# Four edits in a five-part graph network kernel: slots two ahead, rows reloaded earlier, splits in another order, more buffers in the MLP

## The chip, the cores and the metric

One core of a Trainium2 chip runs one program. The metric is the device time of one execution in microseconds (us). The engines are TensorE (PE; its weight loads are PEld), VectorE (DVE), ScalarE (ACT), GpSimd (POOL) and SyncE (SP, which only issues transfers). They run side by side and wait for each other on semaphores.

## What is computed

A graph of 1250 nodes with 512 features and 20000 edges goes through four layers. Each is added to its input and normalised over the row. Cut to the core:

```python
x = _layernorm(x + L0(x))      # degree-weighted neighbour sum of x @ W.T + b
x = _layernorm(x + L1(x))      # 4 experts, 2 sage layers each; the 2 best per node, weighted by softmax
x = _layernorm(x + L2(x))      # layer_norm(x @ Ws.T + mean(x[src]) @ Wn.T + b) * gamma + beta
x = _layernorm(x + L3(x))      # edges, then an MLP
# L3:
msg = relu(x[src] + edge_attr @ W_edge + b_edge)
h = (1.0 + eps) * x + segment_sum(msg, dst, N)
h = gelu(layer_norm(h @ W1 + b1, g1, be1))
h = gelu(layer_norm(h @ W2 + b2, g2, be2))
h = layer_norm(x + h, gA, bA)
m = gelu(h @ M1) @ M2
return layer_norm(h + m, gB, bB)
```

## The kernel before

The nodes are padded to 10 tiles of 128 (NT = 10). Everything is fp32; a product takes three passes over a high part and a low part (fp32r), so most operands are split: ScalarE rounds the high part, VectorE (or GpSimd) subtracts it to get the low part. Each engine has its own program, written by hand in order; there is no scheduler. What an engine has in its queue ahead of an instruction delays it, whatever the instruction itself needs.

**Expert slots (layer 1, second sage layer).** Each node needs only 2 of 4 experts. Its (node, expert) pairs are packed into 23 slots of 128 rows. For a slot GpSimd gathers 128 rows of h (L797) and of the aggregate (L802) from DRAM into one buffer each, TensorE transposes both (`slot_transpose`, L2081 and L2086, 4 passes each), ScalarE and VectorE split them, TensorE makes the product (`slot_product`, L2113 to L2115, 24 passes, 12 for h and then 12 for the aggregate), VectorE adds the expert's bias (L1603), ScalarE applies relu and gate (L1074), GpSimd scatters the rows to DRAM (L791). In GpSimd's queue the scatter of slot s - 3 stands behind the gathers of slot s. A gather may leave when the transposes of the slot before have read the buffer. The routed weights (8 pieces of 1 MB) are loaded in part behind the last aggregate, into the place of what TensorE still reads until then; `routed_hi` and `routed_lo` split them.

**From slots to layer 2.** SyncE reloads the layer-1 rows (`x1_spill`) two tiles at a time and the two expert rows of each node (`rows_back`). VectorE adds them (`gated`, L1620, L1622) and takes statistics (L1627, L1629), GpSimd computes the shift and 1/std, ScalarE normalises (`x2_norm`, L1088) and rounds (`x2_hi`, L1093), VectorE subtracts (`x2_lo`, L1633). With each tile k done, TensorE adds its share to six aggregates (L2130). In ScalarE's queue the rounding of the two layer-2 weight matrices (L1100) stands behind tiles 3 and 6; they are loaded behind the last `rows_back`.

**Layer 2.** Per tile TensorE transposes (`l2_transpose`), ScalarE copies the two transposed rows out as high parts (`x_agg2_hi`, L1115, L1116), VectorE subtracts (`l2_split`, L1657, L1658), TensorE makes the product. VectorE adds the bias and takes statistics (`l2_bias_stats`, L1671 to L1676), scales (`l2_affine`, L1682 to L1693), ScalarE normalises again (`x3_norm`, L1121), VectorE adds the edge bias for the gather table (`table`, L1698). ScalarE's queue has x_agg2_hi(n) and then x3_norm(n - 2). The edge stage follows, paced by GpSimd's row gathers.

**MLP.** 20 rows of work for 10 tiles (first W1 and W2, then M1 and M2), one turn `nodes(q, at)` per row and engine. In turn q TensorE makes the up product of row q and the down product of row q - 2 (`down_product`, in bank 5). h0 of a tile needs its x3 row reloaded, scaled by ScalarE (L1172) and added by GpSimd (L873). The wide split of the hidden row (`s8_hi`, L1209; `s8_lo`, L1786) has one buffer, the statistics of the down product (`y_stats`, L1850) and the output (`y_out`, L1826 to L1861) have one row. In VectorE's turn y_stats(q - 2) stands ahead of s8_lo(q - 1).

## Time and profile before

| | us |
|---|---|
| runs (3), median | 1494.2 (1492.86 to 1496.19) |
| the profiled execution | 1494.62 |
| its span | 1492.9 |
| TensorE busy | 1369.9 (92%) |
| VectorE busy | 844.0 (57%) |
| ScalarE busy | 511.9 (34%) |
| GpSimd busy | 419.6 (28%) |

The stages in this profile, from the span's start: layer 0 and the aggregates up to some 235 us, the expert layers to 641, the slots to 797, the rows for layer 2 to 857, layer 2 to 956, edges to 1210, MLP to the end. Times in the rows are from the span's start. TensorE is the engine with the least idle time, so the waits of TensorE, and what ends them, are where to look.

### The profile page before, as it was taken

The page shows a single profiled execution, that of the slowest core. Times are in us where ns is not written, and L with a number is a line of the kernel's source. Part 1 is how long each engine was busy: PE and PEld are TensorE (multiplying, and loading weights), DVE is VectorE, ACT ScalarE, POOL GpSimd, SP SyncE. Part 2 cuts the span into 40 slices and gives each one's busy share as a digit, 9 for nine tenths or more (in the row PEclk, how much of TensorE's full clock was granted, in tenths as well). Part 3 has the DMA queues.
Part 4 walks back from the last instruction along what each step waited for, and adds up shares of the span by engine and source line. Part 5 has one row for each costly group of instructions (what it writes and reads, how often), then busy time and mean ns, then how long its engine had stood idle before and what let it go on. Part 6 is the DMA issues. An engine that isn't in the chain of part 4 may idle for free.

```text
span 1492.9 us, 18564 instructions
## 1 busy us (share of the span) xinstructions
PE 1369.9 (92%) x6325; PEld 1081.4 (72%) x6325; DVE 844.0 (57%) x1457; ACT 511.9 (34%) x859; POOL 419.6 (28%) x562
## 2 busy tenths in 40 slices
PE   6889999999999999979995698699999979999995
PEld 4668787888888888868884586466666657878884
DVE  7766534423514224332334548688898847996554
ACT  7860212322222222432332422245555433322210
POOL 1001100000031000134442212488888833432111
PEclk9999899999999999999997899899999989999997
DMA  3010101122221211653335301477777751100111
GB/s 115 1 70 31 71 29 59 57 85 78 90 87 44 92 58 50 226 192 118 121 124 203 132 15 71 140 252 247 251 245 248 233 174 36 43 22 22 47 46 43
DMA packets 61247, 159.12 MB, mean 107 GB/s; under 512 B 9456, under 2 KB 9968, under 8 KB 58480
## 3 DMA queue, kind: packets, MB, share of 16 engines
q1 hardware_dynamic: 42448, 98.75, 18.9%
q0 software_dynamic: 18720, 59.30, 12.5%
q8 instruction: 51, 0.84, 0.2%
q14 instruction: 28, 0.23, 0.0%
HBM read 120.45 MB, written 37.57 MB: 106 GB/s over the span
## 4 chain that ended last, share of the span: by engine, by line
PE 67%; DVE 10%; POOL 9%; DMA 8%; issue 4%; ACT 3%; DVEq 0%; POOLq 0%; ACTq 0%; SPq 0%
PE banks L2073 12%; PE banks L2049 10%; PE banks L2050 10%; PE banks L2051 10%; PE banks L2001 3%; PE banks L2037 3%; DMA gathered<-x_table,src_index 3%; POOL gathered L841 3%; POOL gathered_more L841 3%; PE banks L2113 3%; PE banks L2114 3%; PE banks L2115 3%; DMA gathered_more<-x_table,src_index 2%; POOL edge_attr_split L832 2%; DVE banks L1742 1%
## 5 line engine op out<-in xcount | busy, mean ns | idle before, releaser
L2073 PE MATMUL banks<-h_split,adj_src_dst 128*128 128x512 f32 x800 | 182.3, 390 | 0.0
L2073 PEld LDWEIGHTS banks<-h_split,adj_src_dst 128*128 128x128 f32 x800 | 150.2, 188 | 31.0
L2049 PE MATMUL banks<-w_first,x_agg_split 128*128 128x512 f32 x400 | 157.0, 392 | 1.8 <-DVE x_agg_split L1447 1.0
L2050 PE MATMUL banks<-w_first,x_agg_split 128*128 128x512 f32 x400 | 155.9, 390 | 0.0
L2051 PE MATMUL banks<-w_first,x_agg_split 128*128 128x512 f32 x400 | 155.9, 390 | 0.0
L2049 PE MATMUL banks<-w_hi,split 128*128 128x512 f32 x320 | 132.0, 413 | 11.0 <-DVE split L1786 5.9
L2050 PE MATMUL banks<-w_lo,split 128*128 128x512 f32 x320 | 127.3, 398 | 0.0
L2051 PE MATMUL banks<-w_hi,split 128*128 128x512 f32 x320 | 127.2, 398 | 0.0
L1464 DVE TENSOR_TENSOR h_nodes<-banks,bias_first 128x512 f32<-128x512 f32 x40 | 27.7, 692 | 133.6 <-PE banks L2051 133.6
L1161 ACT ACTIVATE messages<-banks 128x512 fp32r<-128x512 f32 x118 | 70.6, 598 | 80.3 <-DVE banks L1742 78.3
L782 POOL DMA_INDIRECT slot_table<-records,slot_of x20 | 20.1, 1007 | 274.0 <-DVE place_f L1550 239.8
L2215 PE MATMUL banks<-w_edge_split,edge_attr_split 128*128 128x512 f32 x157 | 79.8, 509 | 11.7 <-POOL edge_attr_split L832 11.6
L797 POOL DMA_INDIRECT slot_gathered<-h_rows,slot_records x23 | 24.1, 1046 | 234.2 <-DMA h_rows<-h_nodes 135.9
L2049 PEld LDWEIGHTS banks<-w_first,x_agg_split 128*128 128x128 f32 x400 | 75.1, 188 | 17.7 <-DVE x_agg_split L1658 1.3
L2051 PEld LDWEIGHTS banks<-w_first,x_agg_split 128*128 128x128 f32 x400 | 75.1, 188 | 15.8
L2050 PEld LDWEIGHTS banks<-w_first,x_agg_split 128*128 128x128 f32 x400 | 75.2, 188 | 15.1
L841 POOL DMA_INDIRECT gathered<-x_table,src_index x80 | 78.1, 977 | 24.7 <-issue 18.1
L1720 DVE SCALAR_TENSOR_TENSOR messages<-banks,messages 128x512 fp32r<-128x512 f32 x118 | 80.6, 683 | 0.6
L1024 ACT ACTIVATE h_split<-h_nodes 128x512 fp32r<-128x512 f32 x40 | 25.3, 632 | 162.0 <-DVE h_nodes L1464 162.0
L841 POOL DMA_INDIRECT gathered_more<-x_table,src_index x77 | 74.8, 971 | 20.7 <-issue 17.3
L2049 PEld LDWEIGHTS banks<-w_hi,split 128*128 128x128 f32 x320 | 61.5, 192 | 26.2 <-DVE split L1782 8.0
L2113 PE MATMUL banks<-w_routed,slot_split 128*128 x184 | 75.3, 409 | 4.3 <-DVE w_routed L1475 4.3
(293 smaller groups left out, 3038.0 us busy)
## 6 DMA issues: line engine op xcount, KB each, us to landing
h_rows<-h_nodes SPq DMA_DIRECT2D x40, 256.0 KB, 2.0
agg_rows<-agg_nodes SPq DMA_DIRECT2D x40, 256.0 KB, 2.0
edge_attr_raw<-in_edge_attr_dram SPq DMA_DIRECT2D x40, 256.0 KB, 2.7
w_stage<-in_w_dram SPq DMA_DIRECT2D x9, 1024.0 KB, 5.1
w_routed_raw<-in_w_dram SPq DMA_DIRECT2D x8, 1024.0 KB, 7.6
w_raw<-in_w_dram SPq DMA_DIRECT2D x32, 256.0 KB, 3.8
rows_back<-slot_outputs SPq DMA_DIRECT2D x10, 512.0 KB, 4.8
x_for_residual<-x_spill SPq DMA_DIRECT2D x20, 256.0 KB, 2.6
```

What stands on the lines that cost most here:

```text
L841: g.indirect_dma_start(gathered(t), None, x3_table[:, :], bass.IndirectOffsetOnAxis(ap=src_index[:, t:t + 1], axis=0)).then_inc(rows_gathe ...
L1161: nc.scalar.activation(to, psum_bank[r % 4], ACT.Relu).then_inc(message_hi, 1)
L1720: nc.vector.scalar_tensor_tensor(messages[:, at, 1], psum_bank[at], 0.0, messages[:, at, 0].bitcast(F32), ALU.max, ALU.subtract).then_inc( ...
L2001: nc.tensor.matmul(psum_bank[b], adj_dst_src[:, k, n * P:(n + 1) * P], g[:, k, :], start=k == 0 and g is g1_hi, stop=False)
L2037: last = nc.tensor.matmul(psum_bank[2 + n % 2], adj_src_dst[:, k, n * P:(n + 1) * P], g[:, k, :], start=k == 0 and g is g1_hi, stop=k == N ...
L2049: nc.tensor.matmul(out, xh[:, c], wh[:, k, :], start=start and k == 0, stop=False)
L2050: nc.tensor.matmul(out, xh[:, c], wl[:, k, :], start=False, stop=False)
L2051: last = nc.tensor.matmul(out, xl[:, c], wh[:, k, :], start=False, stop=stop and k == KT - 1)
L2073: last = nc.tensor.matmul(psum_bank[2 + m % 2], adj_src_dst[:, k, n * P:(n + 1) * P], h_split[:, half, k], start=k == 0 and half == 0, sto ...
L2113: nc.tensor.matmul(out_, slot_split[:, x, 0, c], hi, start=first and k == 0, stop=False)
L2114: nc.tensor.matmul(out_, slot_split[:, x, 0, c], lo, start=False, stop=False)
L2215: nc.tensor.matmul(psum_bank[r % 4], edge_attr_split[:, b, 0, c], w_edge_split[:, 0], start=True, stop=False)
```

## The change

- **Slots.** TensorE transposes slot 1 among the last aggregates, and slot s + 2 between the two halves of the product of slot s. The last routed weights are loaded without the wait for the stored aggregates, and their splits stand one slot earlier, two in slot 1. The bias rows are laid out in another order: two of them are loaded during the third expert, two after the weights.
- **Rows.** Rows 3 to 9 of layer 1 come back in one transfer once 10 slots are done, rows 0 to 2 behind the first two `rows_back`. The tiles are worked on in the order 3 to 9, 0, 1, 2 (`BACK`).
- **Layer-2 weights.** The two roundings stand behind all ten tiles.
- **Layer 2.** VectorE's split of tile n + 2 stands between `table` and `l2_affine` of tile n; the first multiply waits for the mean only.
- **MLP.** The x3 row of tile 1 has a buffer of its own and is loaded and scaled before the edge stage ends. Hidden row 18 has a split buffer and bank 6 of its own. In VectorE's turns 19 and 20 s8_lo stands ahead of y_stats. beta is added to the x3 row ahead (`x3_beta`), and `affine` adds that sum, so `y_out` has one pass less. First multiplies wait for the mean only.

The core of the diff, in the file's order: SyncE, then ScalarE, VectorE and TensorE.

```diff
+BACK = list(range(3, NT)) + [0, 1, 2]
+FREE_PLACE = (N_NODES + P - 1) // P
...
             sp.wait_ge(aggregated, A_EX + NE * NT)
             load_routed(5)
             load_routed(6)
+            load_routed(7)
...
+            sp.wait_ge(second_linear_done, FREE_PLACE)
+            sp.dma_start(x_nodes[:, 3:, :], x1_spill[:, 3:, :]).then_inc(x1_reloaded[0], 16)
             sp.wait_ge(second_linear_done, SLOTS)
-            reload_x1(0)
             sp.wait_ge(slot_out_stored, 16 * SLOTS)
...
+                if i == 1:
+                    sp.dma_start(x_nodes[:, 0:3, :], x1_spill[:, 0:3, :]).then_inc(x1_reloaded[1], 16)
...
             sp.dma_start(x3_for_h0[:], x3_spill[0]).then_inc(x3_for_h0_loaded, 16)
+            sp.dma_start(x3_second[:], x3_spill[1]).then_inc(x3_for_h0_loaded, 16)
...
-                if n >= 1:
+                if n >= 2:
                     sp.wait_ge(h0_ready, n)
                     sp.dma_start(x3_for_h0[:], x3_spill[n]).then_inc(x3_for_h0_loaded, 16)
                 if n == 0:
+                    sp.wait_ge(h0_ready, 1)
...
                 slot_hi(s_)
-                if s_ < 4:
-                    routed_hi(4 + s_)
+                if s_ == 1:
+                    routed_hi(5)
+                    routed_hi(6)
+                if s_ == 2:
+                    routed_hi(7)
                 slot_relu(s_ - 1)
...
-                if n in (3, 6):
-                    a.wait_ge(w2_loaded, 16)
-                    nc.scalar.copy(w_first[:, n // 6, 0], w2_raw[:, n // 6, 1]).then_inc(weights_hi, 1)
+            a.wait_ge(w2_loaded, 16)
+            for i in (0, 1):
+                nc.scalar.copy(w_first[:, i, 0], w2_raw[:, i, 1]).then_inc(weights_hi, 1)
...
-                need(a, second_linear_done, n, HT_MLP1)
-                nc.scalar.copy(split8[:, 0], psum_all[:, 1:3].rearrange("p a f -> p (a f)")).then_inc(hidden_hi, 1)
+                if at == 2 * NT - 2:
+                    a.wait_ge(y1_normed, NT)
+                else:
+                    need(a, second_linear_done, n - (at == 2 * NT - 1), HT_MLP1)
+                nc.scalar.copy(wide_split(at)[:, 0], psum_all[:, 1:3].rearrange("p a f -> p (a f)")).then_inc(hidden_hi, 1)
...
+            l2_split(0, 0)
+            l2_split(1, 1)
             for n in range(NT):
-                l2_split(n, n % 2)
-            l2_bias_stats(NT - 1, 1)
-            table(NT - 2)
-            l2_affine(NT - 1, 1)
+                l2_bias_stats(n, n % 2)
+                if n >= 1:
+                    table(n - 1)
+                if n + 2 < NT:
+                    l2_split(n + 2, n % 2)
+                l2_affine(n, n % 2)
             table(NT - 1)
...
+            def x3_beta(i):
+                need(v, x3_for_residual_loaded, 16 * (i + 1))
+                nc.vector.tensor_tensor(x3_for_residual[:], x3_for_residual[:], vectors2_last[:, 2], ALU.add).then_inc(normed, 1)
...
-                affine(i, vectors2_last[:, 1], vectors2_last[:, 2])
                 need(v, normed, i + 1)
-                need(v, x3_for_residual_loaded, 16 * (i + 1))
-                nc.vector.tensor_tensor(y2_or_y[:], y2_or_y[:], x3_for_residual[:], ALU.add).then_inc(residual_added, 1)
+                affine(i, vectors2_last[:, 1], x3_for_residual[:], residual_added)
...
+                if at in (2 * NT - 1, 2 * NT):
+                    s8_lo(q - 1, at - 1)
                 if at >= NT + 2:
-                    y_stats(q - 2)
-                if 1 <= at <= 2 * NT:
-                    s8_lo(q - 1)
+                    x3_beta(q - 2)
+                    y_stats(q - 2, at - 2)
+                if 1 <= at < 2 * NT - 1:
+                    s8_lo(q - 1, at - 1)
...
+                    if e + 1 == NE and n == 8:
+                        slot_transpose(1)
...
                     last.then_inc(slot_h_used if first else second_linear_done, 1)
+                    if first:
+                        between()
...
-                if s_ + 1 < SLOTS:
-                    slot_transpose(s_ + 1)
-                slot_product(s_, places)
+                slot_product(s_, places, lambda: slot_transpose(s_ + 2) if s_ + 2 < SLOTS else None)
...
-                    if q >= 3:
-                        pe.wait_ge(linear_biased, B_MLP1 + q - 2)
-                    down_product(0, 2 if q < NT + 2 else 6)
+                    if q >= 3 and q - 2 != 2 * NT - 2:
+                        pe.wait_ge(linear_biased, B_MLP1 + min(q, 2 * NT) - 2)
+                    down_product(0, 2 if q < NT + 2 else 6, q - 2)
```

TensorE, last expert's aggregates (120, 80 and so on are passes) into the first slot; the rows with slot_gathered are the transposes. Before:

```order
L2073 MATMUL banks<-h_split,adj_src_dst 128x512 x120
L2081 MATMUL banks<-ident,slot_gathered 128x128 x4
L2086 MATMUL banks<-ident,slot_gathered 128x128 x4
L2073 MATMUL banks<-h_split,adj_src_dst 128x512 x80
L2120 TENSOR_LOAD slot_place
L2120 ISA x2
L2120 TENSOR_LOAD slot_place
L2120 ISA x2
L2081 MATMUL banks<-ident,slot_gathered 128x128 x4
L2086 MATMUL banks<-ident,slot_gathered 128x128 x4
```

TensorE at the same place, now:

```order
L2105 MATMUL banks<-h_split,adj_src_dst 128x512 x120
L2113 MATMUL banks<-ident,slot_gathered 128x128 x4
L2118 MATMUL banks<-ident,slot_gathered 128x128 x4
L2105 MATMUL banks<-h_split,adj_src_dst 128x512 x60
L2113 MATMUL banks<-ident,slot_gathered 128x128 x4
L2118 MATMUL banks<-ident,slot_gathered 128x128 x4
L2105 MATMUL banks<-h_split,adj_src_dst 128x512 x20
```

The transposes of slot 1 moved ahead of the last 20 passes, and those of slot 2 are gone from the end of this stretch. They now stand inside the product of slot 0, between its h half (w_routed_153 here, its last three passes) and its aggregate half (w_routed_152):

```order
L2147 ISA
L2147 MATMUL banks<-w_routed_153,slot_split 128x512
L2148 ISA
L2148 MATMUL banks<-w_routed_153,slot_split 128x512
L2149 MATMUL banks<-w_routed_153,slot_split 128x512
L2113 MATMUL banks<-ident,slot_gathered 128x128 x4
L2118 MATMUL banks<-ident,slot_gathered 128x128 x4
L2147 ISA
L2147 MATMUL banks<-w_routed_152,slot_split 128x512
```

Every later product is cut in the same way by the transposes of the slot two ahead.

VectorE in layer 2, one tile from its bias add on; y_182 is the row with its bias, z_183 the row scaled, x_agg_split_0_179 the pair of split operands. Before:

```order
L1671 TENSOR_TENSOR y_182<-banks,bias_gamma_beta_181 128x512
L1673 BN_STATS bn_stats<-y_182 128x6
L1676 BN_AGGR bn_mean_var<-bn_stats 128x2
L1698 TENSOR_TENSOR table_rows<-x_nodes,b_edge 128x512
L1682 SCALAR_TENSOR_TENSOR z_183<-y_182,bn_mean_var,bias_gamma_beta_181 128x512
L1685 SCALAR_TENSOR_TENSOR z_183<-z_183,rstd,bias_gamma_beta_181 128x512
L1688 TENSOR_TENSOR z_183<-z_183,x_nodes 128x512
```

VectorE there now:

```order
L1690 TENSOR_TENSOR y_182<-banks,bias_gamma_beta_181 128x512
L1692 BN_STATS bn_stats<-y_182 128x6
L1695 BN_AGGR bn_mean_var<-bn_stats 128x2
L1718 TENSOR_TENSOR table_rows<-x_nodes,b_edge 128x512
L1682 TENSOR_TENSOR x_agg_split_0_179<-banks,x_agg_split_0_179 128x512
L1683 TENSOR_TENSOR x_agg_split_0_179<-banks,x_agg_split_0_179 128x512
L1701 SCALAR_TENSOR_TENSOR z_183<-y_182,bn_mean_var,bias_gamma_beta_181 128x512
L1705 SCALAR_TENSOR_TENSOR z_183<-z_183,rstd,bias_gamma_beta_181 128x512
```

The split (x_agg_split_0_179) moved from ahead of the bias add to between table_rows and the first multiply, and is that of the tile after next.

## Rows read from the trace of the kernel before

**Rows 1.** Waits of TensorE: engine, tile, line, whom for, total us, times, longest.

```profile
PE banks L2130 <- DVE g L1633: 26.6, 3, 15.2
PE banks L2049 <- DVE split L1786: 5.9, 2, 3.0
```

**Rows 2.** One line's instructions: min/median/max ns, first and last start, slot products.

```profile
L2113 PE MATMUL banks<-w_routed,slot_split x184: 387/390/789, 641.2 to 796.8; 128*128 x184
```

**Rows 3.** Chain that ended last, first slots: start, us, what.

```profile
642.56 8.40 DMA slot_gathered<-agg_rows,slot_records
...
678.23 0.44 PE banks L2081 x4
```

**Rows 4.** Timeline, first slots: start, us, engine, line, operation, idle time before it.

```profile
649.43 2.29 DVE L1475 TENSOR_TENSOR w_routed<-w_routed_raw,w_routed 128x2048 fp32r<-128x2048 f32 x1 [1.11 <-ACT w_routed L1038]
649.66 2.88 POOL L797 DMA_INDIRECT slot_gathered<-h_rows,slot_records  x1 [6.16 <-PE banks L2081]
```

**Rows 5.** Timeline, a slot in the middle: TensorE's transposes, GpSimd's gather and scatter.

```profile
697.07 0.60 PE L2081 MATMUL banks<-ident,slot_gathered 128*128 128x128 f32 x4
...
697.94 0.96 POOL L797 DMA_INDIRECT slot_gathered<-h_rows,slot_records  x1 [2.79 <-PE banks L2081]
...
700.49 1.00 POOL L791 DMA_INDIRECT slot_outputs<-slot_out,slot_records  x1 [0.33 <-ACT slot_out L1074]
...
703.40 0.60 PE L2081 MATMUL banks<-ident,slot_gathered 128*128 128x128 f32 x4
```

**Rows 6.** One line's instructions, landing: L797 (h), then L802 (aggregate), 23 each.

```profile
DMA to landing us min/median/max: 3.1/3.3/8.7
...
DMA to landing us min/median/max: 3.3/3.6/8.4
```

**Rows 7.** Chain that ended last, between slots and layer 2.

```profile
812.77 0.69 DVE gated L1620
...
819.84 0.70 DVE gated L1620
...
824.59 8.95 DMA w_raw<-in_w_dram
833.57 1.90 ACT w_first L1100
...
837.47 0.70 DVE gated L1620
```

**Rows 8.** Timeline of ScalarE behind the ten tiles.

```profile
855.00 2.42 ACT L1109 ACTIVATE agg_nodes<-banks,deg_inv 128x512 f32<-128x512 f32 x4 [1.51 <-PE banks L2130]
```

**Rows 9.** Timeline of VectorE and ScalarE in layer 2, one tile.

```profile
901.46 0.18 DVE L1693 BATCH_NORM_AGGREGATE outer_mean_var<-bn_stats 128x2 f32<-128x6 f32 x1
...
904.06 0.59 ACT L1115 CAST x_agg_split<-banks 128x512 fp32r<-128x512 f32 x1 [0.27 <-PE banks L2150]
...
905.79 0.75 DVE L1682 SCALAR_TENSOR_TENSOR z<-y,bn_mean_var,bias_gamma_beta 128x512 f32<-128x512 f32 x1 [0.70 <-POOL rstd L757]
...
908.93 0.18 DVE L1693 BATCH_NORM_AGGREGATE outer_mean_var<-bn_stats 128x2 f32<-128x6 f32 x1 [0.15 <-DVE bn_stats L1690]
...
910.45 0.81 ACT L1121 ACTIVATE x_nodes<-z,outer_shift,outer_rstd 128x512 f32<-128x512 f32 x1 [5.30 <-POOL outer_shift L827]
```

**Rows 10.** Chain that ended last, start of the MLP.

```profile
1220.85 5.99 DMA x_for_h<-x_spill
...
1229.78 1.30 DVE y_or_m L1804
```

**Rows 11.** Timeline of ScalarE and VectorE, end of the MLP.

```profile
1457.04 1.03 ACT L1219 ACTIVATE y_or_m<-banks 128x1024 f32<-128x1024 f32 x1 [8.03 <-PE banks L2265]
...
1461.38 1.19 DVE L1786 TENSOR_TENSOR split<-banks,split 128x1024 fp32r<-128x1024 f32 x1
...
1481.18 0.69 DVE L1850 TENSOR_TENSOR y_or_y<-banks,edge_sums 128x512 f32<-128x512 f32 x1 [2.74 <-PE banks L2051]
...
1488.11 0.55 DVE L1861 TENSOR_SCALAR out_tile<-y_or_y,outer_mean_var,outer_rstd 128x512 f32<-128x512 f32 x1 [0.93 <-POOL outer_rstd L763]
```

More of the change, by code:

```diff
@@ L872, in h0 @@
                 row = edge_sums[:, bass.ds(n, 1)].rearrange("p a f -> p (a f)")
-                g.tensor_tensor(row, x3_for_h0[:], row, ALU.add).then_inc(h0_ready, 1)
+                x3 = x3_second if isinstance(n, int) and n == 1 else x3_for_h0
+                g.tensor_tensor(row, x3[:], row, ALU.add).then_inc(h0_ready, 1)
             def last_w3_lo(q):
@@ L2130, in _ @@
                         last = nc.tensor.matmul(psum_bank[2 + n], adj_src_dst[:, k, n * P:(n + 1) * P], g2[:, half, k],
[L2131 to L2132 removed]
+                                                start=i == 0 and half == 0, stop=i == NT - 1 and half == 1)
+                    if i == NT - 1:
                         last.then_inc(aggregated, 1)
```

126 lines of the change are left out of this document (65 added, 61 removed).

## The prediction

> **What bounds the kernel now.** I read the waits of TensorE first, then for each wait the chain of waits and the timeline around it. TensorE is busy for most of the span, so only two sorts of time can go: idle time of TensorE, and stretches that another engine paces. TensorE's longest wait in the whole trace is for the layer-2 features, 26.6 us in 3 waits; at the MLP's end there are two of 3.0 us [rows 1]. The expert slots run from 641.2 to 796.8 [rows 2], one each 6.33 us in the middle [rows 5]. Their first four took until 678.2 [rows 3]: 37.0 us for four products and three sets of transposes. One set of 8 transposes is about 0.9 us (697.07 until the next gather leaves at 697.94), so the work is 4 x 6.33 - 0.9 = 24.4 us, and 12.6 us are lost.
>
> **Slots, the start.** Before, the gather for slot 2 was issued when TensorE had finished the last aggregate; it took 8.40 us to land, where 3.6 is the median [rows 3, 6], because 3 MB of routed weights and four bias rows were in flight. The change transposes slot 1 one aggregate earlier and slot 2 inside slot 0, so that gather leaves before the weights; slot 2 no longer waits. Gather 3 now meets the weights instead. Followed: first product at 641.2, slot 2's transposes at 644, gather 3's aggregate rows issued at 646.0; at 3.6 us plus most of the same surcharge (bounds 3.6 and 8.4, I take 7.3, nearer to the row beside the same loads) they land at 653.3, where TensorE wants them at 650.4. The rest follows from ScalarE and VectorE, which now cut weights 5 and 6 in a row (2.29 us each [rows 4]) ahead of the bias add of slot 0; so the first scatter leaves at 656.6, gather 4 after it at 657.9, and slot 3 ends near 674 with slot 5's transposes already done. Before, that point is 678.2 + 0.9 = 679.1. Gain 5.1; I take **4.5**, and 0 to 8 as bounds (no gather late: 8; each as late as 8.40: 0).
>
> The row of [rows 4] shows the gather for slot 3 taking 2.88 us to issue on GpSimd instead of 0.96 [rows 5], beside VectorE's 2.29 us weight split. With two splits in a row it could be held 4.6 us; in my times no gather stands beside them. The Trainium skill (SBUF — State Buffer, Who interferes with whom) infers that a tensor_tensor takes only the shared pair's read interface and leaves descriptor generation alone. The trace speaks against that here; by the rule this term has no such risk, by the row up to 2 us of it.
>
> **Slots, the steady part.** Before, a slot's gathers leave 0.87 us after its product's predecessor ended (697.94 against 697.07) and the scatter follows at 3.42 (700.49) [rows 5]; nobody waits. Now the transposes stand at mid product, 2.7 us later, and GpSimd reaches the scatter first: 3.42, gather 4.7, second gather 5.97 after the end of slot s. It must land by 6.33 + 2.73 + 0.44 = 9.50. With 3.6 us it lands at 9.57. So the slack of some 0.8 us is gone, and the loop scatter, gathers, transposes, half a product spans two slots: 5.97 + L + 0.44 + 2.73 = 9.14 + L, a period of 6.37 at L = 3.6. Some 17 slots lose 0.04 to 0.1 each: -1.0. Beside that, layer-1 rows 3 to 9 (1.8 MB) come in one transfer after slot 10, and share the DMA engines with two gathers. One gather without slack is then late by 8.4 - 3.6 = 4.8 at most, by 0 if it slips through; half of it, **-2.5**. Together -3.5 (0 to -8).
>
> The Trainium skill (DMA: Bandwidth & Descriptors, Queues, rings and completion order) says that each DMA engine takes turns between its queues a whole packet at a time. By that the gather gets its turn whatever the size of the reload, and the surcharge is that of [rows 3] again, 4.8 and not 2.5: the sum would be 2.3 us less.
>
> **Layer-2 features.** In the chain the weights w_raw are issued at 824.59 and take 8.95; ScalarE, which stands in its queue before the norm of node tile 4, waits for them, copies 1.90 us, and the next sums start at 837.47 [rows 7]. Two node tiles take 819.84 - 812.77 = 7.07, so the next should have been at 826.9: 10.6 us lost. The change puts the copies behind all ten tiles; then the weights (landed at 833.5) are there long before 842. What is late next is ScalarE: two copies of 1.90 and the small one stand before its scaling of the first aggregate, which in before starts at 855.00 [rows 8], 844.4 on the new scale; it starts at 846.4, and TensorE waits 0.8 in all. The order of tiles (3 to 9, 0 to 2) costs nothing, fewer reloads share the row transfers. VectorE's weight splits stay where they were. Gain **9.8** (8 to 12).
>
> **Layer 2.** From tile 3 on VectorE paces: 908.93 - 901.46 = 7.47 us a tile, of which 0.70 is a wait for GpSimd's rstd [rows 9]. The change lets the first multiply start without it and fills the gap with the split of tile n+2. But that split needs ScalarE's two copies, and they stand in ScalarE's queue behind the norm of tile n-1, which waits for the end of VectorE's affine of n-1. The loop: last aggregate operation to norm 1.52 (908.93 to 910.45), norm 0.8, the two copies 1.0 (0.59 each, overlapping, less 0.1 for a start before the norm's end), split 1.2, affine to its last operation 3.14 (905.79 to 908.93) [rows 9]: 7.67 a tile, 0.2 more than before. Tiles 0 to 2 lose 1.6, since their first affine now stands behind a split; tiles 3 to 7 lose 1.0; tile 8 has no split and wins 1.4. Sum **-1.2** (+4 if the split is never late, -3).
>
> **MLP, start.** Row tile 1 is now loaded and scaled in the edge stage, but TensorE's first product hid that transfer already. What counts is tile 2: its load (5.99 us from 1220.85 [rows 10]) now leaves at 1217.8, directly behind the vectors, which themselves leave 1.5 later; I let it land at 1227.5, 0.7 later than before. VectorE's first multiply no longer waits for rstd (1.30 [rows 10]); the second does, so 1.3 less 0.6 of later rstd: **+0.7** (-0.5 to 2.4).
>
> **MLP, end.** Before, the wide split of hidden row 18 waits for product 17 and its statistics (split at 1461.38). Now it has its own buffer and bank and stands first: ScalarE's gelu at 1457.04, its copy done at 1459.0, split 1.2 [rows 11], so product 18 starts at 1460.3 and not at 1462.6. Then VectorE paces. A tile's statistics and output took 1488.11 - 1481.18 + 0.55 = 7.48 [rows 11]; without the add of x3 (one pass of this shape with its gap, 0.73) and with the first multiply under the rstd wait (0.79) it is 5.96, but the beta add, another pass of 0.69, stands ahead. Tile 17: 1460.9 to 1466.8; the split of row 19, 1.2; tile 18: 1468.8 to 1474.8; tile 19 waits for its x3 row, which can load only from 1472.3, 2.7 us, plus the beta add: 1475.75 to 1481.7, against 1488.66. TensorE's last product ends at 1474 to 1476 at either clock, so it is hidden. Gain **6.9** (5 to 7.5).
>
> **Sum.** 4.5 - 3.5 + 9.8 - 1.2 + 0.7 + 6.9 = 17.2 us. The profiled execution took 1494.6; 1477.4. The median of the runs is 0.4 below it: **1477.0**.
>
> **Rivals.** (a) Slots starved a little: L = 3.9 all along (0.3 above the median) gives a period of 6.52, 17 x 0.15 = 2.6 us more, and the reload costs the full 4.8: 1482. For it: no slack is left; against: 3.6 is measured beside the same three transfers. (b) The slots wait nowhere, the reload is hidden: 3.5 less and 1.5 more at the start: 1472. (c) Layer 2 is paced by VectorE alone, 7.47 - 0.70 = 6.8 a tile: 7 x 0.7 in place of -1.2, so 6 us more gain: 1471. Against it stands ScalarE's order. (d) Slower than before: the loop through GpSimd decides in every slot. From (9.14 + L)/2 the whole gain is gone at 1 us a slot, L = 5.6; at L = 8.4, which one landing shows, the period is 8.8 and 17 slots cost 41: 1515. Against it: no landing in the middle of the slots is near that. (e) The change doesn't do what it says: some other wait holds ScalarE or the slots as before, and the time stays within 3 us of 1494.
>
> **Chances.** Forecast 0.60 (own range 1473 to 1481), (a) 0.14, (b) 0.12, (c) 0.07, (d) 0.04, (e) 0.03. The range reaches from (b) and (c) to (a) and the slower bounds of the slots: **1470 to 1484**. About 0.2%, 3 us, is what runs of this kernel can tell from no change. Faster 0.93, same 0.03, slower 0.04.
>
> **What would show it.** The wait for w_raw is gone from the chain and TensorE starts the layer-2 aggregates' last tile some 10 us earlier after the slots' end. In the slots: gather issues 4.7 us after a product's end, directly behind the scatter; a period of 6.37 to 6.45; one longer gap after slot 10. In layer 2 VectorE waits about 0.5 and then 0.4 us a tile on ScalarE, with a period near 7.7. At the end the first 3.0 us gap is under 1 us, the second under 2, and the last tile starts on the landing of its x3 row. The prediction fails if the slots' landings stretch, or if a wait stands behind w_raw that the trace of before hides.

## The result, and the profile after

The changed kernel takes 1486.8 us (median of 6 runs, 1484.6 to 1489.4), the kernel before in the same comparison 1494.2. The ratio is 0.9949, with a 95% interval of 0.9930 to 0.9968: 7.4 us faster, well clear of no change, where 17.2 were forecast. 1486.8 lies above the range of 1470 to 1484.

The profiled execution has a span of 1484.4 us. The waits of TensorE in it (engine, tile, line, whom for, total us, times, longest), beside [rows 1]:

```profile
PE banks L2164 <- DVE g L1658: 19.2, 4, 15.6
...
PE banks L2118 <- DMA slot_gathered<-agg_rows,slot_records: 8.1, 4, 3.3
PE banks L2147 <- DVE slot_split L1590: 3.1, 1, 3.1
...
PE banks L2113 <- DMA slot_gathered<-h_rows,slot_records: 1.8, 3, 0.9
...
PE banks L2081 <- DVE split L1810: 1.2, 1, 1.2
...
PE banks L2081 <- DVE split_more L1810: 0.6, 1, 0.6
```

The 26.6 us for features fell to 19.2, and the two waits of 3.0 at the MLP's end shrank to 1.2 and 0.6 (split and split_more). In their place stands 8.1 us for gathered rows in the slots. To see what each stretch won or lost I cut both spans at the same places: the first and the last pass of L2113 (now L2147) in the slot products, the first layer-2 aggregate behind the features (L2139, now L2173), the last table row, the first and the tenth gelu of the MLP, and the last output.

| stretch (us) | before | after | gain | forecast |
|---|---|---|---|---|
| up to the first slot product | 641.2 | 639.6 | 1.6 | 0 |
| slots | 155.6 | 163.2 | -7.6 | 1.0 |
| rows and features for layer 2 | 61.1 | 51.4 | 9.7 | 9.8 |
| layer 2 | 97.2 | 99.3 | -2.1 | -1.2 |
| edges and start of the MLP | 277.3 | 275.8 | 1.5 | 0.7 |
| first half of the MLP | 112.0 | 113.2 | -1.2 | 0 |
| second half and end | 143.7 | 137.2 | 6.5 | 6.9 |
| output | 4.8 | 4.7 | 0.1 | 0 |

The forecast of the slots is 4.5 - 3.5 = 1.0. The first stretch does not answer to the change alone: it took 639.6 to 643.6 over the kernels below, most of which have the same code there. The first half of the MLP took 112.0 to 114.8, in kernels with the old MLP too. So behind the slots every stretch came within 1.2 us of its term, and the slots missed theirs by 8.6. The edges of the cuts, which answer to [rows 2] for the slots:

```profile
L2147 PE MATMUL banks<-w_routed,slot_split x184: 387/389/776, 639.6 to 802.8; 128*128 x184
```

```profile
L2173 PE MATMUL banks<-g,adj_src_dst x80: 389/389/499, 854.2 to 884.9; 128*128 128x512 f32 x80
```

**The slots' start.** TensorE's timeline, where it waited (start, us, what, and in brackets the idle time before it and what ended it):

```profile
649.68 0.66 PE L2113 MATMUL banks<-ident,slot_gathered 128*128 128x128 f32 x4 [0.86 <-DMA slot_gathered<-h_rows,slot_records]
...
656.59 0.49 PE L2147 MATMUL banks<-w_routed,slot_split 128*128 x1 [3.07 <-DVE slot_split L1590]
...
660.04 0.66 PE L2113 MATMUL banks<-ident,slot_gathered 128*128 128x128 f32 x4 [0.45 <-DMA slot_gathered<-h_rows,slot_records]
663.37 1.12 PE L2118 MATMUL banks<-ident,slot_gathered 128*128 128x128 f32 x4 [2.68 <-DMA slot_gathered<-agg_rows,slot_records]
```

Four waits, 7.1 us together. The last comes from one row of GpSimd's timeline and one of VectorE's that stand beside each other:

```profile
657.97 3.06 POOL L815 DMA_INDIRECT slot_gathered<-agg_rows,slot_records  x1 [0.31 <-issue]
```

```profile
657.92 2.29 DVE L1496 TENSOR_TENSOR w_routed<-w_routed_raw,w_routed 128x2048 fp32r<-128x2048 f32 x1 [0.99 <-ACT w_routed L1052]
```

The gather took 3.06 us to issue instead of 0.95, beside the split of weight 7, as in [rows 4]. Behind it TensorE ran at 1.2 GHz until 669, its passes 0.43 us apart instead of 0.23: 12 of them, 2.4 us more. The stretches (length, busy of PE, PEld, DVE, ACT, POOL, then the granted clock, DMA share, GB/s):

```profile
650.00:660.00 10.00, 6.52 (x32) 4.86 (x29) 7.17 (x6) 4.93 (x5) 3.98 (x3) 1.00 0.48 179
664.00:669.00 5.00, 5.00 (x15) 3.95 (x14) 0.00 (x0) 0.00 (x0) 1.06 (x2) 0.50 0.39 110
720.50:724.00 3.50, 3.50 (x11) 2.98 (x12) 0.00 (x0) 0.00 (x0) 0.94 (x1) 0.55 0.56 228
724.00:728.00 4.00, 4.00 (x19) 3.23 (x19) 1.38 (x2) 0.95 (x2) 0.00 (x0) 1.00 0.22 66
```

**The steady slots.** From the transposes of slot 5 to those of slot 22 are 17 periods. They start at 671.98 and 788.95: 117.0 us, where 17 x 6.33 is 107.6, so 9.4 are lost. One period holds more than half of it:

```profile
716.58 0.60 PE L2113 MATMUL banks<-ident,slot_gathered 128*128 128x128 f32 x4
720.50 1.12 PE L2118 MATMUL banks<-ident,slot_gathered 128*128 128x128 f32 x4 [3.31 <-DMA slot_gathered<-agg_rows,slot_records]
...
727.94 0.60 PE L2113 MATMUL banks<-ident,slot_gathered 128*128 128x128 f32 x4
```

11.36 us, 5.0 too long: the aggregate rows that meet the reload land 7.0 us after their gather is issued, TensorE waits 3.31 and then runs mostly at half clock until 724 (the third stretch above). The two transfers side by side (KB where known, us from issue to landing):

```profile
x_nodes<-x_spill SPq DMA_DIRECT2D x1, 1792.0 KB, 8.6
...
slot_gathered<-agg_rows,slot_records POOLq DMA_INDIRECT x1, 7.0
```

Three more periods take 7.81, 7.21 and 7.46, 3.5 too long together, each behind one late landing:

```profile
742.66 0.66 PE L2118 MATMUL banks<-ident,slot_gathered 128*128 128x128 f32 x4 [1.25 <-DMA slot_gathered<-agg_rows,slot_records]
...
762.16 0.65 PE L2113 MATMUL banks<-ident,slot_gathered 128*128 128x128 f32 x4 [0.52 <-DMA slot_gathered<-h_rows,slot_records]
...
782.99 0.66 PE L2118 MATMUL banks<-ident,slot_gathered 128*128 128x128 f32 x4 [0.90 <-DMA slot_gathered<-agg_rows,slot_records]
```

The other 13 lose 0.9 in all, 0.07 each, as forecast. GpSimd's order is the forecast one, scatter and then gathers without a gap (a slot in the middle, against [rows 5]):

```profile
735.00 1.00 POOL L804 DMA_INDIRECT slot_outputs<-slot_out,slot_records  x1 [2.85 <-ACT slot_out L1088]
736.31 0.96 POOL L810 DMA_INDIRECT slot_gathered<-h_rows,slot_records  x1 [0.31 <-issue]
737.57 0.95 POOL L815 DMA_INDIRECT slot_gathered<-agg_rows,slot_records  x1 [0.30 <-issue]
```

**Rows and features.** The chain of waits, against [rows 7, 8] (start, us, what): w_raw is gone, and its two copies stand behind the ten tiles.

```profile
846.82 0.82 ACT x_nodes L1105
848.29 3.62 ACT w_first L1117 x2
852.42 1.74 ACT agg_nodes L1126 x3
854.20 9.36 PE banks L2173 x40
```

**Layer 2**, one tile on VectorE, against [rows 9]:

```profile
910.25 0.69 DVE L1718 TENSOR_TENSOR table_rows<-x_nodes,b_edge 128x512 f32<-128x512 f32 x1 [0.55 <-ACT x_nodes L1138]
...
911.21 0.69 DVE L1682 TENSOR_TENSOR x_agg_split<-banks,x_agg_split 128x512 fp32r<-128x512 f32 x1 [0.27 <-ACT x_agg_split L1133]
...
918.94 0.69 DVE L1682 TENSOR_TENSOR x_agg_split<-banks,x_agg_split 128x512 fp32r<-128x512 f32 x1 [0.27 <-ACT x_agg_split L1133]
```

VectorE waits twice on ScalarE, 0.55 and 0.27; the tile takes 7.73 where 7.67 was forecast.

**The MLP's end**, the last tile on VectorE, against [rows 11]:

```profile
1473.29 0.69 DVE L1875 TENSOR_TENSOR x_for_residual<-x_for_residual,vectors_last 128x512 f32<-128x512 f32 x1
1473.90 0.68 DVE L1881 TENSOR_TENSOR y_or_y<-banks,edge_sums 128x512 f32<-128x512 f32 x1
...
1479.67 0.55 DVE L1890 TENSOR_SCALAR out_tile<-y_or_y,outer_mean_var,outer_rstd 128x512 f32<-128x512 f32 x1 [0.93 <-POOL outer_rstd L776]
```

1473.90 to the end of out_tile is 6.3 us, against 7.48 before.

### The profile page after: what moved, and what is told of

It is laid out like the page before. It is cut to its first block, busy times and chain, and to the rows that moved or that the text cites. A ratio compares the mean times of both kernels' runs of the same rounds, so it can differ in the third digit from the quotient of the medians.

```text
span 1484.4 us, 18607 instructions
## 1 busy us (share of the span) xinstructions
PE 1365.2 (92%) x6325; PEld 1074.6 (72%) x6325; DVE 843.4 (57%) x1457; ACT 509.7 (34%) x859; POOL 417.8 (28%) x562
## 3 DMA queue, kind: packets, MB, share of 16 engines
q1 hardware_dynamic: 42016, 98.75, 19.2%
## 4 chain that ended last, share of the span: by engine, by line
PE 56%; DVE 14%; POOL 9%; DMA 9%; issue 6%; ACT 4%; SPq 0%; DVEq 0%; POOLq 0%; ACTq 0%
PE banks L2105 12%; PE banks L2081 8%; PE banks L2083 8%; PE banks L2082 8%; PE banks L2033 3%; PE banks L2069 3%; DMA gathered<-x_table,src_index 3%; POOL gathered L854 3%; POOL gathered_more L854 3%; DMA gathered_more<-x_table,src_index 2%; PE banks L2147 2%; PE banks L2148 2%; PE banks L2149 2%; POOL edge_attr_split L845 2%; DVE banks L1766 2%
## 5 line engine op out<-in xcount | busy, mean ns | idle before, releaser
L2081 PE MATMUL banks<-w_hi,split 128*128 128x512 f32 x312 | 127.1, 407 | 6.5 <-DVE split L1806 5.0
L2083 PE MATMUL banks<-w_hi,split 128*128 128x512 f32 x312 | 122.9, 394 | 0.0
L2082 PE MATMUL banks<-w_lo,split 128*128 128x512 f32 x312 | 122.6, 393 | 0.0
L2147 PE MATMUL banks<-w_routed,slot_split 128*128 x184 | 75.2, 408 | 3.1 <-DVE slot_split L1590 3.1
L2231 PE MATMUL banks<-messages,onehot_dst_r 128*128 128x512 f32 x145 | 61.7, 426 | 16.8 <-DVE messages L1744 16.4
```

The lines of the kernel that those rows point to most:

```text
L2081: nc.tensor.matmul(out, xh[:, c], wh[:, k, :], start=start and k == 0, stop=False)
L2082: nc.tensor.matmul(out, xh[:, c], wl[:, k, :], start=False, stop=False)
L2083: last = nc.tensor.matmul(out, xl[:, c], wh[:, k, :], start=False, stop=stop and k == KT - 1)
L2147: nc.tensor.matmul(out_, slot_split[:, x, 0, c], hi, start=first and k == 0, stop=False)
L2231: nc.tensor.matmul(psum_bank[4 + w % 2], onehot_dst_r[:, r % 8, i], messages[:, r % 4, 0], start=first, stop=False)
```

## The experiments

Each was run against the kernel before on the same chip. All times are medians; the kernel before took 1494.2 us beside the changed kernel and 1493.7 to 1495.4 beside the others, so differences of 1 us between two kernels of different comparisons say nothing. "Slots" is the stretch of the table above.

**w2_only** is the kernel before with one edit:

```diff
-                if n in (3, 6):
-                    a.wait_ge(w2_loaded, 16)
-                    nc.scalar.copy(w_first[:, n // 6, 0], w2_raw[:, n // 6, 1]).then_inc(weights_hi, 1)
+            a.wait_ge(w2_loaded, 16)
+            for i in (0, 1):
+                nc.scalar.copy(w_first[:, i, 0], w2_raw[:, i, 1]).then_inc(weights_hi, 1)
```

> The kernel before, with one edit alone: ScalarE rounds the two layer-2 weight matrices behind all ten tiles. Theory: the 10.6 us in which TensorE waited for the features because ScalarE waited for w_raw are real time. The wait goes, 0.8 comes back behind the tiles: from the end of the last slot product to the first layer-2 product 51 us instead of 60.9, and the whole time 1484.5. Rival (the time is given back): the edge stage is paced by GpSimd's gathers, which could start no earlier, or layer 2 starts with a ScalarE that is late; the time stays at 1494 (within 2).

1484.2 us against 1493.7, ratio 0.9936 (0.9916 to 0.9957). The stretch from the slots to layer 2 took 51.2 in place of 61.1; behind it two stretches kept their length and two of the MLP took 1.7 and 1.2 longer in this profile. TensorE's waits for the features:

```profile
PE banks L2130 <- DVE g L1633: 18.1, 4, 15.3
```

So this single edit is worth 9.5 us by the medians, more than the whole change brought (7.4), and the medians show nothing given back.

**gather_first**, the changed kernel with

```diff
-                if s_ >= 3:
-                    slot_scatter(s_ - 3)
+                if s_ >= 4:
+                    slot_scatter(s_ - 4)
```

> The changed kernel, with GpSimd's queue in another order: the gathers of slot s + 4 stand ahead of the scatter of slot s. Theory A (the gather leaves too late because it stands behind the scatter): the aggregate gather leaves 4.9 us after a product's end instead of 5.97, so landings up to 4.6 us do no harm; the three single waits of 1.25, 0.90 and 0.52 us go, that beside the row reload drops from 3.31 to 2.2, and at the start gather 4 leaves near 651 instead of 656.7, so the waits of 0.45 and 2.68 and the half clock behind them (12 passes, 2.4 us) go: 8 us less, 1479. The scatter leaves 1.3 us later and the next bias waits for it, which nobody waits for. Theory B (contention alone, whatever the order): the landings stay as late as they are and only 1 us is won: 1486. Theory C: the later scatter holds the one slot_out buffer, VectorE's bias and with it the next split: slower, over 1489.

1488.5 us, 0.9964 of before (0.9950 to 0.9977): nothing won over the changed kernel. Theory A got its first half: no late gather stopped TensorE beyond the first slots. The waits moved (TensorE's timeline, then VectorE's beside the longest):

```profile
699.23 0.49 PE L2147 MATMUL banks<-w_routed,slot_split 128*128 x1 [1.31 <-DVE slot_split L1590]
...
724.13 0.79 PE L2147 MATMUL banks<-w_routed,slot_split 128*128 x1 [5.63 <-DVE slot_split L1590]
```

```profile
721.23 0.69 DVE L1624 TENSOR_TENSOR slot_out<-banks,bias_second 128x512 f32<-128x512 f32 x1 [7.65 <-DMA slot_outputs<-slot_out,slot_records]
723.18 0.69 DVE L1590 SCALAR_TENSOR_TENSOR slot_split<-banks,slot_split 128x512 fp32r<-128x512 f32 x1 [1.27 <-ACT slot_split L1057]
```

Two more waits for this split, 0.57 and 0.76, stand at 746.5 and 766.6. Now it is the scatter that leaves and lands late. slot_out has one buffer, so the bias waits for the scatter before; behind the bias in VectorE's queue, and behind the relu in ScalarE's, stands the split that TensorE waits for. That is the mechanism of theory C, and its price just about eats what the earlier gathers won. The 17 periods of the steady part took 120.0 us, 3.1 more than in the changed kernel, and the start won that back. The two orders of GpSimd's queue only choose which of two loops has no slack.

**both_slack** takes gather_first and moves the h split of the next slot ahead of bias and relu (on ScalarE likewise):

```diff
-                slot_lo(s_)
+                slot_agg_lo(s_)
+                if s_ + 1 < SLOTS:
+                    slot_h_lo(s_ + 1)
                 slot_bias(s_ - 1)
```

> The changed kernel with gathers ahead of scatters on GpSimd as in gather_first, and on ScalarE and VectorE the h split of slot s + 1 ahead of relu and bias of slot s - 1. Theory A (a scatter that lands late held slot_out, so the bias, and behind it in VectorE's queue the split that TensorE waits for): now no split stands behind the bias; a scatter may land 2.7 us late. The period is 6.33 with no single waits, the reload costs 2 at most, the wait of 3.07 for the split of slot 2 falls below 1.5: 9 less than the changed kernel, 1478. Theory B: the bias, now at mid product, is late for the bank of the slot after next, and the time stays at 1486.

1482.0 us, 0.9904 of before (0.9885 to 0.9923). The slots took 151.6 in place of 163.2. All waits of TensorE in them:

```profile
PE banks L2160 <- DVE slot_out L1634: 4.1, 2, 2.5
PE banks L2126 <- DMA slot_gathered<-h_rows,slot_records: 0.8, 1, 0.8
PE banks L2131 <- DMA slot_gathered<-agg_rows,slot_records: 0.5, 1, 0.5
```

The stray waits are gone, and the split of slot 2 is in time, but its bank then waits for the bias of slot 0 (1.57). The reload still costs 5.1, where 2 at most was expected: waits of 0.47 and 2.50, and then a lower clock (granted 0.66 in this stretch), so its period takes 11.11 us and the next 6.65:

```profile
719.00:724.00 5.00, 4.75 (x15) 3.80 (x16) 0.80 (x2) 1.51 (x3) 1.00 (x1) 0.66 0.14 56
```

Of the 11.6 won there 2.1 went again behind the slots, as the last scatters left later; the median is 4.8 below the changed kernel's. The rest of the difference between profile and median lies in stretches that the edit doesn't touch (643.0 us up to the slots in this profile, 639.6 in that of the changed kernel).

**Who pays for what in the slots.** Four kernels, two ahead or one ahead, with or without the reload inside. reload_after moves the reload behind the slots, in four parts; slots_undone puts everything in the slots back as before and keeps the reload; neither does both.

```diff
-            sp.wait_ge(second_linear_done, FREE_PLACE)
-            sp.dma_start(x_nodes[:, 3:, :], x1_spill[:, 3:, :]).then_inc(x1_reloaded[0], 16)
             sp.wait_ge(second_linear_done, SLOTS)
+            sp.dma_start(x_nodes[:, 3:5, :], x1_spill[:, 3:5, :]).then_inc(x1_reloaded[0], 16)
```

> The changed kernel, the layer-1 rows reloaded only once the slots are done, in four parts between the rows_back transfers. Theory A: the reload costs the wait of 3.31 us and 1.5 us at half clock: 4.8 less, 1482, and single waits of 0.5 to 1.3 us stay in the slots, where one 16 KB instruction fetch falls into a landing. Theory B (it is behind all late landings): 9 us less, 1478. Theory C: it comes back behind the slots, where the transfers then share the engines with rows_back: 1486.

> The changed kernel with the slots as before: transposes one slot ahead and in front of the product, weights, their splits and bias rows in the old order. The reload of rows 3 to 9 behind slot 10 stays, as do the edits of the rows, layer 2 and the MLP. Theory A (two ahead takes the slack of a landing away, and that costs more than it brings at the start): the slots take 156 us as before, and 3 more for the reload, in place of 163.6: 1482.5. Theory B (the reload is what the slots lost, two ahead is neutral or better): the slots take 163 or more: 1487 or above.

> The edits of slots_undone and of reload_after together: slots one ahead as before, and no reload while they run; rows, layer 2 and MLP stay changed. With reload_after (two ahead, no reload, 153.9 us of slots) it shows what two ahead is worth by itself. Theory A: 156 us as before, so two ahead wins 2.1 and the whole time is 1483.5. Theory B (two ahead wins the 4.5 of my forecast at the start and loses them in single late landings): 154 or less, 1481.

| kernel | slots | median | ratio to before |
|---|---|---|---|
| changed (two ahead, reload) | 163.2 | 1486.8 | 0.9949 |
| slots_undone (one ahead, reload) | 161.8 | 1487.2 | 0.9943 (0.9926 to 0.9959) |
| reload_after (two ahead) | 153.9 | 1481.6 | 0.9916 (0.9899 to 0.9933) |
| neither (one ahead) | 155.5 | 1481.4 | 0.9915 (0.9898 to 0.9933) |

By the medians the reload costs 5.2 us with the slots two ahead and 5.8 with the slots one ahead; by the ratios, which take out the difference between the comparisons, 4.9 and 4.2. Two ahead by itself is worth 0.4 with the reload and -0.2 without it, less than the spread. The slots of the same code vary by 1 to 3 us from profile to profile (163.2, 164.2 and 161.1 in the changed kernel, l2_free and mlp_end_undone). Theory B of slots_undone is what came, with 161.8 for its 163. For reload_after the medians are those of theory A (4.8 for the reload); in the profile the slots are 9.3 shorter and the rows behind them 1.0 longer.

The steady part alone, the 17 periods from the transposes of slot 5 to those of slot 22, parts the two causes. With one ahead it takes 107.7 us without the reload (neither, and the kernel before) and 113.9 with it: the reload is all that is lost. With two ahead it takes 110.1 without the reload (reload_after) and 117.0 with it. So two ahead, whose loop has no slack, loses 2.4 with no reload in flight, and 4.0 and 5.9 in two more kernels without one (extra_16k and extra_row, below). What it loses there it had won at the start, which is why the whole is neutral. With one ahead the reload is a single wait, with a lower clock behind it (0.69 from 730 to 734):

```profile
729.46 1.11 PE L2104 MATMUL banks<-ident,slot_gathered 128*128 128x128 f32 x4 [4.55 <-DMA slot_gathered<-h_rows,slot_records]
```

A version that leaves the reload out altogether (no_reload) gave no time, so the split between what the reload costs in the slots and what its transfer costs elsewhere rests on these four.

**pieces**, the changed kernel with the reload as seven transfers:

```diff
-            sp.wait_ge(second_linear_done, FREE_PLACE)
-            sp.dma_start(x_nodes[:, 3:, :], x1_spill[:, 3:, :]).then_inc(x1_reloaded[0], 16)
+            for i in range(3, NT):
+                sp.wait_ge(second_linear_done, FREE_PLACE + i - 3)
+                sp.dma_start(x_nodes[:, i, :], x1_spill[:, i, :]).then_inc(x1_reloaded[0], 16)
```

> The changed kernel with the reload in seven transfers of 256 KB, one behind each of the slots 10 to 16, in place of one of 1.8 MB. Theory A (every byte that shares the engines with a gather without slack is paid): each piece delays a landing by some 0.7 us, 4.9 together, only the half clock goes: 1485.5. Theory B (what costs is that one landing is late by more than any slack): the pieces are nearly free, the slots take 155 us and the whole time is 1482.

1483.1 us (1480.1 to 1488.5), 0.9931 of before (0.9908 to 0.9955), slots 157.9. Between the two theories: the long wait and its half clock are gone, five waits of 0.4 to 1.2 us stay.

**l2_free** changes the order of layer 2 in the changed kernel; on ScalarE the copies of tile n + 2 stand ahead of the norm of tile n - 1, and on VectorE:

```diff
+                if n + 2 < NT:
+                    l2_split(n + 2, n % 2)
                 if n >= 1:
                     table(n - 1)
-                if n + 2 < NT:
-                    l2_split(n + 2, n % 2)
```

> The changed kernel with layer 2 in another order: on ScalarE the two copies of tile n + 2 stand ahead of the norm of tile n - 1, on VectorE the split of tile n + 2 ahead of the table row of tile n - 1. Theory: the period of 7.74 us comes from ScalarE's order, through the waits of 0.55 and 0.27 us on VectorE; without them it is VectorE's own work, 6.9, seven tiles gain 0.8 each: 5.6 less, 1481. Rival: TensorE (transposes and product 6.4, and its wait of 1.2 to 1.5 for the split) sets the period too, and it stays at 7.5 or more: 1485 or 1486.

1481.7 us, 0.9913 of before (0.9886 to 0.9939), 5.1 less than the changed kernel; layer 2 took 93.8. The last statistics of three tiles:

```profile
908.91 0.18 DVE L1713 BATCH_NORM_AGGREGATE outer_mean_var<-bn_stats 128x2 f32<-128x6 f32 x1
915.63 0.18 DVE L1713 BATCH_NORM_AGGREGATE outer_mean_var<-bn_stats 128x2 f32<-128x6 f32 x1
922.33 0.18 DVE L1713 BATCH_NORM_AGGREGATE outer_mean_var<-bn_stats 128x2 f32<-128x6 f32 x1
```

6.71 us a tile, VectorE's own work: it has no wait in these tiles. The loop through ScalarE was the price of the new place of the split, as the prediction had it; both queues were reordered at once, so what each order is worth alone is not shown.

**mlp_end_undone**, the changed kernel with one split buffer, bank 5, statistics ahead of the split, and two passes for beta and the x3 row (here the part in VectorE's turns):

```diff
-                if at in (2 * NT - 1, 2 * NT):
-                    s8_lo(q - 1, at - 1)
                 if at >= NT + 2:
-                    x3_beta(q - 2)
                     y_stats(q - 2, at - 2)
-                if 1 <= at < 2 * NT - 1:
+                if 1 <= at <= 2 * NT:
                     s8_lo(q - 1, at - 1)
```

> The changed kernel with the MLP's end as before: one split buffer and bank 5 for hidden row 18, the statistics ahead of the split, beta and the x3 row added in two passes. The waits for the mean alone and the start of the MLP stay changed. Theory (my term for the end, less what the mean-only wait keeps, 0.8 in the last tile): 6 more than the changed kernel, 1492.8. Rival (TensorE's half clock behind its two 3.0 us waits is the larger part, or most of it is the shorter last tile): 2 to 3 more, 1489.5.

1493.6 us, 0.9995 of before (0.9981 to 1.0009): 6.8 more than the changed kernel. The last stretch took 143.2 in place of 137.2. The end's term stands.

**Late landings and instruction fetches.** The DMA view of the changed kernel over the three late landings names one transfer that isn't the program's, a 16 KB packet on the instruction queue q8 (MB, share of the 16 engines; below, us to landing). First 737.5 to 742.7, then the h rows of 756.9 to 762.2 (which has the same q8 row), then 778.3 to 783.0:

```profile
q8 instruction: 1, 0.02, 2.1%
...
slot_gathered<-agg_rows,slot_records POOLq DMA_INDIRECT x1, 5.0
...
slot_gathered<-h_rows,slot_records POOLq DMA_INDIRECT x1, 5.2
...
q8 instruction: 1, 0.02, 1.3%
...
slot_gathered<-agg_rows,slot_records POOLq DMA_INDIRECT x1, 4.6
```

The period that met the reload had one too. In the kernel before five such fetches fell between 697 and 779 us as well, and its gathers landed after 3.1 to 4.1 us; they leave at another point of the product. In gather_first, with the gathers earlier, scatters took the delay: 4.9, 4.2 and 4.4 us to land with a fetch in flight beside them, and its three short waits stand there. Two runs tried to make such a landing on purpose, on reload_after: a 16 KB copy within DRAM beside the gathers of every other slot, and a 14 KB row into one partition.

```diff
+            for s_ in range(10, SLOTS - 2, 2):
+                sp.wait_ge(slot_out_ready, s_ + 1)
+                sp.dma_start(x_nodes[0:1, 3:NT, :], x1_spill[0:1, 3:NT, :]).then_inc(extra_done, 16)
```

> reload_after with one more transfer of 16 KB from DRAM to DRAM, as one row, issued by SyncE when the relu of slots 6, 8, ... 20 is done, so that it runs beside the gathers that follow; the slots between have none. In each trace so far the gathers that landed late had one instruction fetch of 16 KB (queue q8) in flight. Theory A (a single 16 KB transfer occupies one DMA engine for about 1 us and all of a landing waits for that engine's share): landings beside the eight copies are 4.5 to 5.2 us instead of 3.6, each costs TensorE 0.5 to 1.5 us, those of the odd slots stay: 8 us more than reload_after, 1489. Theory B (the fetches only coincide with the late landings, or the copy is spread over all engines): 1482.

> reload_after with one transfer of 14 KB, one row of one partition into free space, behind the relu of slots 10, 12, ... 20 (six in all). In extra_16k the copy was cut into 32 small packets over the engines and the landings stayed; a row into one partition should go as few packets on one engine, as an instruction fetch does. Theory A (a landing waits for the one engine that the long packet holds): gathers beside the copies land in 4.4 us or more instead of 3.6 and TensorE waits 0.4 to 1.5 us in up to six slots, those of the other slots stay: 3 to 5 us more than reload_after, 1485. Theory B (the fetches only coincide with late landings): landings stay, 1481.5.

extra_16k took 1480.2 us (0.9906, 0.9889 to 0.9922); its copies went out as 32 packets each. extra_row took 1482.1 (0.9920, 0.9892 to 0.9948), theory B's number. But neither run decides between its theories, because the copies moved too early. In extra_row the packet of the first copy moves between 726.0 and 726.5 (the first line, from the DMA view of that half microsecond), and the h gather behind it is issued at 726.88 (the second, from GpSimd's timeline):

```profile
q1 hardware_dynamic: 1, 0.01, 11.8%
```

```profile
726.88 0.97 POOL L821 DMA_INDIRECT slot_gathered<-h_rows,slot_records  x1 [0.30 <-issue]
```

The other copies of extra_row stand in the same place, only the second one beside the tail of a landing that was late already; those of extra_16k moved at the issue of the h gather. All four waits of 0.6 us or more behind slot 10 of extra_row had a fetch in flight (landings 4.3 to 5.3), which went out 1.5 to 3.0 us behind the issue of the aggregate gather. Whether a long packet that moves during a landing makes it late is therefore open. From slot 6 on and away from the reload, every landing over 4.4 us had a fetch in flight, in the traces of both kernels and of the runs above; other gathers with a fetch in flight landed in 3.2 to 4.3. That the one causes the other is not shown. With the slots one ahead such landings cost nothing: w2_only has four of 4.3 to 5.3 with a fetch in flight (gathers issued at 697.7, 699.0, 716.7 and 718.0), and no wait of TensorE for gathered rows behind slot 3.

**best1 and best2.** best1 is both_slack with the order of l2_free and the reload of pieces. best2 puts the bias of slot 0 between the splits of weights 5 and 6, and in the last three slots the bias ahead of the next h split:

```diff
                 if s_ == 1:
                     routed_lo(5)
+                    slot_bias(0)
                     routed_lo(6)
...
-                if s_ + 1 < SLOTS:
+                if s_ < SLOTS - 3:
                     slot_h_lo(s_ + 1)
```

> both_slack with the order of layer 2 of l2_free and the reload in seven transfers of 256 KB, one behind each of the slots 10 to 16. If the parts add up: 9 for the slots, 5.2 for layer 2 (as measured in l2_free) and 2 for the reload: 1471. If the smaller transfers each still make a landing late, or the two share a gain: 1474 or more.

> best1 with two changes of order: VectorE adds the bias of slot 0 between the splits of weights 5 and 6 (TensorE waited 1.59 us for it), and in the last three slots the bias stands ahead of the next h split again, so the last scatters leave earlier (from the last product's start to the first layer-2 aggregate's start best1 took 18.2 us, the changed kernel 16.4). Both hold: 1.3 and 1.8 less, 1467. If the split of slot 2 then comes late by as much, and the rows are paced by VectorE anyway: 1469 or 1470.

best1 took 1469.8 us, 0.9835 of before (0.9818 to 0.9851); best2 1467.0 (1465.4 to 1468.7), 0.9818 (0.9799 to 0.9838), 27 us faster than the kernel before and 20 faster than the change. In best1 the slots took 146.8 with no wait of TensorE behind slot 2. In best2 they took 146.3 and the stretch behind them 51.3 in place of 53.2, which is most of its gain; at the start the bias is in time and the split of slot 2 late instead (1.24).

## Why the prediction failed, step by step

- **Layer-2 features: right.** 9.8 forecast, 9.7 in the profile, 9.5 alone (w2_only).
- **MLP, end: right.** 6.9 forecast, 6.5 in the profile, 6.8 when undone. The two waits came out at 0.6 and 1.2 us, as forecast.
- **MLP, start: within the noise.** 0.7 forecast, 1.5 seen, in a stretch that took 275.5 to 278.1 over all kernels with this edit.
- **Layer 2: the loop was right, its start mis-sized.** 7.73 a tile against 7.67; the loss was 2.1 and not 1.2. By the last statistics of tile 2, counted from the first aggregate behind the features, tiles 0 to 2 lost 2.1 where 1.6 was forecast. That the loop through ScalarE is the cause is shown by the two waits on it and by l2_free, and rival (c), 6.8 a tile, is what came when the order was changed (6.71).
- **Slots, start: mis-sized.** The first scatter left at 655.4 and the gather for slot 4 at 656.7, as forecast on that base (655.0 and 656.3). But "no gather stands beside them", the weight splits, was false: the second gather of slot 4 was held to 3.06 us, and the wait behind it took TensorE to half clock for 5 us, 2.4 us of its time. Forecast was a gain of 4.5 at the end of slot 3. It was 1.7: product 4 started 37.7 us behind the first product before, and 36.0 behind it now (639.6 to 675.6). With the same code at the start, six other traces gained 1.4 to 4.6. The two largest gains, 4.4 in mlp_end_undone and 4.6 in reload_after, had the gather held as long, but waits of only 1.9 and 1.8 us behind it and a granted clock of 1.00. So the 4.5 was within reach, and what decides on the half clock is open. The sentence that the Trainium skill (SBUF — State Buffer, Who interferes with whom) infers of tensor_tensor would have no such delay; this row speaks against it as [rows 4] did.
- **Slots, steady part: the step that failed.** 3.5 forecast, 9.4 lost. The period of 6.37 was right in 13 of 17 slots (0.9 lost, 1.0 forecast). Two things were not. The reload cost 5.0, where I took the half of 4.8: the median and the ends of [rows 6] gave 0 to 4.8, and there was no reason to take the middle. Its 5.0 is not the 4.8 of that bound either: the landing was 3.4 late (7.0 for 3.6), and the half clock behind the wait, which the sum had nowhere, added 1.7. The Trainium skill (DMA: Bandwidth & Descriptors, Queues, rings and completion order), by whose rule of turns by whole packets I had put the full 4.8, stands with the trace in kind: the gather landed in 7.0 us beside a reload that took 8.6. And three single landings of 4.6 to 5.2 cost 3.5, which a forecast by the median, with the slack at zero, cannot see; with the reload gone two ahead still lost 2.4 to 5.9 there. Rival (a) had the full reload but put the rest on a landing that is slower all along; its 1482 was too low because the start failed as well.
- **Rival (d)**, the loop through GpSimd in every slot, did not come: the landings kept their median of 3.6. Its time was also added up wrongly; from 1477.0 its 41 in place of 1.0 gives 1517 and not 1515.

Theory A of gather_first failed by a step of the same kind: it gave the scatter's landing no price, because in the old order nobody waited for it.

## What to carry to other kernels

An edit that moves work ahead of a wait also takes the slack out of the loop around it. Price such an edit by the late landings and not by the median, and look for the loop in which the slack now is zero: with one queue that issues gathers and scatters, putting the one first starves the other, and only taking the consumer's bias out of the way of the next split gave both room. A large transfer beside the gathers was paid here in both arrangements, with the slots one ahead too (6.2 us of the steady part), because the landings beside it came later than either loop's slack (7.0 us with the slots two ahead, 10.1 with one ahead), and a lower clock of TensorE behind the wait came on top. Moving it out of the loop took that away, cutting it into pieces more than half of it.

## What the runs showed of the hardware that I had not expected

- Waits of TensorE of 2.68 and 3.31 us were followed by a lower clock: the granted clock was 0.50 from 664 to 669 (1.2 GHz) and 0.55 from 720.5 to 724. The wait of 3.07 that ended at 656.6 was not: 650 to 660 had 1.00 (2.4 GHz). What tells these apart is open.
- From slot 6 on and away from the reload, gathers of 256 KB landed in 3.1 to 4.4 us without an instruction fetch of 16 KB in flight, and in 3.2 to 5.6 with one (5.6 in mlp_end_undone, issued at 694.06). The cause is open.
- A tensor_tensor of 128x2048 with both inputs in SBUF holds a GpSimd gather for 3.06 us instead of 0.95; with only part of it beside the gather it was 2.48 (gather_first, 653.70). In these two rows and in the one of [rows 4] the gather is through 0.82 us behind the end of the tensor_tensor.
